# Moving the correlation between chunks of the feed-forward matmuls, and reordering VectorE around it

### Which function is being tuned?

```python
def attention(Q, K, V):                       # 32 rows of 128 x 1024, 8 heads; K = V = ctx
    corr = ifft(fft(q) * conj(fft(k))).real   # along the 128 positions, per channel
    w, idx = top_k(corr, 9)                   # the nine best delays of each channel
    w = softmax(w)
    return sum(w[i] * v[min(pos + idx[i], 127)] for i in range(9))
def ffn(x, A, B, Wr):                         # 64 experts of rank 16, the 16 best of each position
    G = softmax over the top 16 of x @ Wr.T, 0 elsewhere
    return einsum(h * G, B) * 2.0, with h = einsum('nd,krd->nkr', x, A)
x = x + attention(layernorm(x), ctx, ctx)
x = x + ffn(layernorm(x), A, B, Wr)
```

### Which lines change?

On TensorE the correlation of zf, with the matmul of KO behind it, moves: in s = 0 from behind h groups 2 and 1 to between them, in s = 1 from behind the first half of y to its sixth chunk of eight. On VectorE the sum x2 comes ahead of the product we, the sum of zf ahead of the product wo, and the gate product of h group 1 behind choose_delays. No arithmetic is added or taken away.

```diff
--- before.py
+++ after.py
@@ -369,8 +369,10 @@
                                  (aw[0][:, c, lo:hi], aw[1][:, c, lo:hi]), c == 0, c == NC - 1)
                 last.then_inc(h_mm, 1)
 
-            def y_half(h, j):
+            def y_half(h, j, correlated=None):
                 for c in range(NC):
+                    if h == 0 and c == 5 and correlated is not None:
+                        correlate(correlated)
                     if h == 0 and c % 4 == 0:
                         pe.wait_ge(t_hi, 4 * j + c // 4 + 3)
                         pe.wait_ge(t_lo, 4 * j + c // 4 + 3)
@@ -396,6 +398,17 @@
                 three(P_Q[:, :], const("even_fwd"), pair(q_op), True, True).then_inc(q_mm, 1)
 
             start_unit(0)
+
+            def correlate(u):
+
+                pe.wait_ge(zc, u + 1)
+                pe.wait_ge(ke_r_out, u + 1)
+                pe.wait_ge(ke_i_out, u + 1)
+                for t in range(NT):
+                    last = nc.tensor.matmul(P_CORR[:, t * L:(t + 1) * L], zf[:, t * L:(t + 1) * L], corr_inv,
+                                            start=True, stop=True)
+                last.then_inc(corr_mm, 1)
+                three(P_KO[:, :], const("odd_fwd_v"), pair(c_op), True, True).then_inc(ko_mm, 1)
 
             def body(m, k, att, back, ffn, more):
                 i = 2 * m + k
@@ -453,24 +466,16 @@
                         after(pe, result, 2 * j)
                         pe.wait_ge(x2, 2 * i - 2 if back else 2 * ROWS)
                         h_group(2, j)
+                        if att:
+                            correlate(u)
                         h_group(1, j)
                     if ffn and s == 1:
                         if isinstance(m, int) and i == 2:
                             pe.wait_ge(lo_staged, len(jobs) - NC)
-                        y_half(0, j)
-                    if att:
-
-                        pe.wait_ge(zc, u + 1)
-                        pe.wait_ge(ke_r_out, u + 1)
-                        pe.wait_ge(ke_i_out, u + 1)
-                        for t in range(NT):
-                            last = nc.tensor.matmul(P_CORR[:, t * L:(t + 1) * L], zf[:, t * L:(t + 1) * L], corr_inv,
-                                                    start=True, stop=True)
-                        last.then_inc(corr_mm, 1)
-
-                        if not ffn:
-                            after(pe, ko_out, u)
-                        three(P_KO[:, :], const("odd_fwd_v"), pair(c_op), True, True).then_inc(ko_mm, 1)
+                        y_half(0, j, correlated=u if att else None)
+                    if att and not ffn:
+                        after(pe, ko_out, u)
+                        correlate(u)
                     if ffn and s == 0:
                         pe.wait_ge(x2, 2 * i - 1 if back else 2 * ROWS)
                         h_group(0, j)
@@ -800,24 +805,25 @@
                         dve.wait_ge(ke_r_out, u + 1)
                         dve.wait_ge(q_swapped, u + 1)
                         tt(zf[:, :], P_Q[:, :], ke_r[:, s, :], ALU.mult).then_inc(q_real, 1)
+                    if back:
+
+                        dve.wait_ge(out_mm, z + 1)
+                        dve.wait_ge(res_in[1 - k], 16 * (m + k))
+                        half = res[:, 1 - k, s * CH:(s + 1) * CH]
+                        tt(half, half, P_OUT[s][:, :], ALU.add).then_inc(x2, 1)
                     if prev:
                         after(dve, ze_lo, v)
                         dve.wait_ge(we_swapped, v + 1)
                         tt(we[:, :], P_WE[:, :], ke_r[:, 1 - s, :], ALU.mult).then_inc(e_real, 1)
+                    if att:
+                        dve.wait_ge(q_real, u + 1)
+                        dve.wait_ge(q_terms, u + 1)
+                        tt(zf[:, :], zf[:, :], qs[:, :], ALU.add).then_inc(zc, 1)
+                    if prev:
                         after(dve, zo_lo, v)
                         dve.wait_ge(wo_swapped, v + 1)
                         dve.wait_ge(ko_out, v + 1)
                         tt(wo[:, :], P_WO[:, :], ko_r[:, :], ALU.mult).then_inc(o_real, 1)
-                    if back:
-
-                        dve.wait_ge(out_mm, z + 1)
-                        dve.wait_ge(res_in[1 - k], 16 * (m + k))
-                        half = res[:, 1 - k, s * CH:(s + 1) * CH]
-                        tt(half, half, P_OUT[s][:, :], ALU.add).then_inc(x2, 1)
-                    if att:
-                        dve.wait_ge(q_real, u + 1)
-                        dve.wait_ge(q_terms, u + 1)
-                        tt(zf[:, :], zf[:, :], qs[:, :], ALU.add).then_inc(zc, 1)
                     for n in jobs_of(m, i, s, 0):
                         stage_lo(n)
                     if s == 1 and back:
@@ -828,11 +834,10 @@
                     if ffn and s == 0:
                         gates(j)
                         gate_h(2, j)
-                    if ffn and s == 0:
-                        gate_h(1, j)
                     if att:
                         choose_delays(u, P_CORR)
                     if ffn and s == 0:
+                        gate_h(1, j)
                         gate_h(0, j)
                     if ffn and s == 1:
                         add_up(0, j, k)
```

More of the change, by code:

```diff
@@ L802, in body @@
                         tt(zf[:, :], P_Q[:, :], ke_r[:, s, :], ALU.mult).then_inc(q_real, 1)
[L803 to L810, removed]
                     if back:
@@ L816, in body @@
                         tt(half, half, P_OUT[s][:, :], ALU.add).then_inc(x2, 1)
+                    if prev:
+                        after(dve, ze_lo, v)
+                        dve.wait_ge(we_swapped, v + 1)
+                        tt(we[:, :], P_WE[:, :], ke_r[:, 1 - s, :], ALU.mult).then_inc(e_real, 1)
                     if att:
@@ L820, in body @@
                         tt(zf[:, :], zf[:, :], qs[:, :], ALU.add).then_inc(zc, 1)
+                    if prev:
+                        after(dve, zo_lo, v)
+                        dve.wait_ge(wo_swapped, v + 1)
+                        dve.wait_ge(ko_out, v + 1)
+                        tt(wo[:, :], P_WO[:, :], ko_r[:, :], ALU.mult).then_inc(o_real, 1)
                     for n in jobs_of(m, i, s, 0):
```

### Where does the old version spend its time?

How to read it: one execution, slowest core, us unless ns; L and a number is a source line. 1 busy time by engine, 2 the same in 40 slices (tenths; PEclk the granted TensorE clock), 3 DMA queues, 4 the chain that set the end, 5 groups by cost and what they waited for, 6 DMA issues and landing times.

```text
span 1359.0 us, 24056 instructions
## 1 busy us (share of the span) xinstructions
PE 1244.8 (92%) x6464; PEld 1031.9 (76%) x6464; DVE 1081.3 (80%) x3492; ACT 982.5 (72%) x1762; POOL 824.5 (61%) x774
## 2 busy tenths in 40 slices
PE   2559999999999999999999999999999999999998
PEld 2337788778778877878877787888778788777886
DVE  6788888888888888888788878878887887888742
ACT  6767777777777777777777777777777877877630
POOL 2656576566557656656765765676576567557620
PEclk9969999999999999999999999999999999999999
DMA  6221111101111110111111011111101111110000
GB/s 201 97 86 55 63 63 40 63 23 62 62 62 62 39 62 23 62 62 62 62 39 62 23 62 62 62 62 39 62 23 62 62 62 60 40 58 28 32 32 31
DMA packets 29438, 77.04 MB, mean 57 GB/s; under 512 B 4320, under 2 KB 4448, under 8 KB 29408
## 3 DMA queue, kind: packets, MB, share of 16 engines
q1 hardware_dynamic: 29408, 76.69, 16.1%
HBM read 59.90 MB, written 16.78 MB: 56 GB/s over the span
## 4 chain that ended last, share of the span: by engine, by line
DVE 45%; PE 23%; issue 18%; ACT 12%; DVEq 1%; DMA 0%; SPq 0%; ACTq 0%; POOL 0%; POOLq 0%
PE bank L348 7%; DVE w L714 6%; PE bank L350 6%; PE bank L349 6%; DVE rest L701 5%; DVE rest L709 5%; DVE top L696 4%; DVE next L705 4%; ACT wo_s L489 3%; ACT qs L489 3%; DVE stats L687 3%; DVE t_lo L795 3%; DVE act_in L726 2%; PE bank L467 2%; DVE w L720 2%
## 5 line engine op out<-in xcount | busy, mean ns | idle before, releaser
L348 PE MATMUL bank<-aw_hi,t_hi 128*128 128x288 f32 (+1 forms) x768 | 252.5, 329 | 1.1 <-DVE t_lo L795 1.1
L350 PE MATMUL bank<-aw_hi,t_lo 128*128 128x288 f32 (+1 forms) x768 | 252.6, 329 | 0.0
L349 PE MATMUL bank<-aw_lo,t_hi 128*128 128x288 f32 (+1 forms) x768 | 252.4, 329 | 0.0
L650 POOL TENSOR_TENSOR qs<-qs,ke_i 128x512 f32<-128x512 f32 x64 | 82.7, 1293 | 276.6 <-ACT ke_i L554 276.6
L348 PE MATMUL bank<-bt_hi,t_hi 128*128 128x512 f32 x512 | 203.1, 397 | 1.7 <-DVE t_lo L795 1.1
L350 PE MATMUL bank<-bt_hi,t_lo 128*128 128x512 f32 x512 | 203.3, 397 | 0.0
L349 PE MATMUL bank<-bt_lo,t_hi 128*128 128x512 f32 x512 | 203.2, 397 | 0.0
L348 PEld LDWEIGHTS bank<-aw_hi,t_hi 128*128 128x128 f32 x768 | 144.7, 188 | 14.2 <-issue 1.3
L349 PEld LDWEIGHTS bank<-aw_lo,t_hi 128*128 128x128 f32 x768 | 144.7, 188 | 12.9
L350 PEld LDWEIGHTS bank<-aw_hi,t_lo 128*128 128x128 f32 x768 | 144.8, 188 | 11.5
L583 ACT ACTIVATE w<-bank,neg_max 128x128 f32<-128x128 f32 x256 | 73.0, 368 | 109.4 <-DVE rest L701 109.4
(11 more groups left out here) (113 smaller groups left out, 3459.9 us busy)
## 6 DMA issues: line engine op xcount, KB each, us to landing
xa<-x SPq DMA_DIRECT2D x32, 512.0 KB, 3.2
c<-ctx SPq DMA_DIRECT2D x64, 256.0 KB, 3.4
res<-x SPq DMA_DIRECT2D x32, 512.0 KB, 3.6
out<-y SPq DMA_DIRECT2D x32, 512.0 KB, 2.9
y<-b_t SPq DMA_DIRECT2D x10, 256.0 KB, 2.6
res<-a_t SPq DMA_DIRECT2D x6, 256.0 KB, 4.1
y<-a_t SPq DMA_DIRECT2D x5, 256.0 KB, 3.4
act_in<-a_t SPq DMA_DIRECT2D x5, 256.0 KB, 4.3
```

Of the source, the lines that this page charges most:

```text
L348: nc.tensor.matmul(dst, st[0], mv_[0], start=start, stop=False)
L349: nc.tensor.matmul(dst, st[0], mv_[1], start=False, stop=False)
L350: return nc.tensor.matmul(dst, st[1], mv_[0], start=False, stop=stop)
L650: tt(qs[:, :], qs[:, :], ke_i[:, s, :], ALU.mult).then_inc(q_terms, 1)
```

### How fast was the old version?

| | |
|---|---|
| time, median of 3 runs | 1358.38 us (1356.9 to 1360.94) |
| time of the profiled execution | 1360.85 us |
| its span | 1359.0 us |
| granted TensorE clock | 0.987 of full speed |
| TensorE matmul busy | 1244.8 us, 92% |
| VectorE busy | 1081.3 us, 80% |
| ScalarE busy | 982.5 us, 72% |
| GpSimd busy | 824.5 us, 61% |
| correlation (L467), 512 matmuls | 71.4 us, 285 ns each |
| w products (L714), 256 | 120.9 us, 526 ns each |
| TensorE before the w transposes (L414), from 300 to 1250 us | 34.0 us of waiting for w, 48 times, 1.0 us at most |

### Faster or slower?

The edit hardly moved the run time (+0.3%).

The changed kernel takes 1362.52 us (median of 8 runs, 1361.5 to 1366.98) against 1358.38 us before (8 runs as well): a ratio of 1.003, 95% interval 1.0021 to 1.0039, so slower by about 4 us. Its profiled execution took 1363.25 us, 2.4 us more than that of before.

What follows compares the result with a forecast made beforehand. The prediction took TensorE, almost without gaps except waits for w (about 1.6 us of a 39.7 us row), as the bound. Per row 0.25 - 0.2 us, about zero, over 30 rows; it gave 1357 us, range 1338 to 1371.

Steps and rivals of the forecast that it cites:

- The balance of a loop row: Main loop: s = 0 changes by about +0.2 to +0.3 us, s = 1 gains 0.1 to 0.3 us, about zero per row.
- w of s = 0 put 0.7 us earlier: Half s = 0: w comes some 0.7 us earlier and no longer binds; TensorE does.
- The mechanism behind both: VectorE shares something with GpSimd: the zf sum waits for we_s, then takes 0.56 us; w products meet GpSimd's run.
- over 30 rows within a few microseconds of before: Whole kernel: the row sum of 0.25 - 0.2 us, about zero, carried over 30 rows.
- its way to faster: Sum not held by we_s, or products slip between GpSimd's operations: 1.0 us a row, 1328 us; faster by over 0.3% 0.38.
- the waits for w: TensorE at the ends of halves: 1.00 us in s = 1, 0.41 (nearer 0.6) in s = 0; about 1.6 us a row.
- The strongest way to slower: s = 1 gains nothing, s = 0 stalls 0.8 us: 0.4 us a row, 1370 us; slower by over 0.3% 0.34.

### Why was the prediction wrong?

The prediction gave 1357 us, about no change, and a slightly better chance to faster than to slower. The kernel became 4 us slower, 0.3%.

**Main cause.** In the main loop the change gives and takes nearly the same. TensorE now stands about 0.8 us in s = 0 for zf (s = 0 from 19.65 to 19.98 us), and s = 1, where w comes earlier, shrinks from 20.06 to 19.74 us; over the loop (rows 4 to 29) the changed kernel gains 0.8 us. What makes it slower and not equal is the new place of x2 (the sum of res and the output of attention) on VectorE: it is ahead of zf's sum and waits for the load of res. In s = 0 of rows 30 and 31, behind the loop, the load lands 6.2 and 7.8 us into the half instead of about 5.8, TensorE stands 1.7 and 2.1 us, and the two halves take 21.2 and 21.6 us instead of 19.7: 3.5 us. With x2 of s = 0 alone put back behind the product wo these halves took 20.0 us and the kernel 1360.2 us, 2.3 us less.

**Why nothing was won.** With the correlation of s = 0 alone put back behind h group 1 the kernel took 1338.3 us, 24 us less than with the whole change and 1.5% less than before it: that one place spends more than all that the rest gains. By the trace before, the result of that correlation lay there for 1.15 us until VectorE turned to it. In s = 0 w comes 1.19 us earlier with the whole change and still 1.04 us earlier with the correlation put back.

**The balance of a loop row was right.** The prediction said that s = 0 would lose 0.2 to 0.3 us, with zf due 0.8 us late; it lost 0.33 us, with matmul starts 0.93 us apart where 0.13 is the pace (628.49, 629.42). It said that s = 1 would win 0.1 to 0.3 us; it won 0.32 us. A row of 39.7 us stayed 39.7 us. One term in it was too small, w of s = 0 put 0.7 us earlier and measured 1.19, but past the first 0.6 us TensorE no longer waits for w, so this changes nothing in the sum.

**The mechanism behind both was right.** The prediction read from the rows that a w product and the zf sum end just after an operation of GpSimd does, and took them to be held by it. With GpSimd's we_s held back until the sum is done, the sum takes 0.68 us instead of 1.02, and a w product that did not wait before takes 1.37 us as GpSimd's zo_lo now runs beside it. The Trainium skill, page "SBUF — State Buffer", section "SBUF: two separate sides", says that a VectorE operation with two SBUF inputs and a GpSimd operation that reads SBUF contend for a shared pair of ports, an exclusive lock which the one that starts first keeps for its whole instruction. The trace agrees: in row 30 the sum, both of whose inputs are in SBUF as those of GpSimd's wo_s are, asked at 1224.37 us, 0.01 us after wo_s had begun, and took 1.80 us instead of 0.68.

**The step that failed: "over 30 rows within a few microseconds of before".** It carried one row of the loop to all rows, and the loop has 26. So the cost of x2's new place, 3.5 us in the two rows behind the loop, was put at nothing, and no reason was given. The idle stretch of VectorE was there, but x2 has an operand that is not: before, x2 stood 8 us into the half, behind wo, and never waited for the load; now it could start 4.3 us into the half and waits for the load in 31 halves, 49.1 us in all. In the loop the wait ends before GpSimd's we_s would let the sum start anyway, so it is free, but by half a microsecond only (0.47 us in the row shown). The prediction did not look at when the load lands.

**The figure did not follow from the sum either.** A loss of 0.25 us and a gain of 0.2 us in each of 30 rows make 1.5 us of loss, 1360 us; the stated 1357 us lies on the other side of before, with no term that leads there. The low end of the range, 1338 us, is also above the 1328 us that the prediction itself gave for its way to faster. That the measured time lies inside the range is in part luck: the loss came from rows for which the sum had no term.

**A premise that cost nothing here but would mislead.** The prediction took the waits for w as what an earlier correlation can give back. In s = 0 it could give back almost none of it: with the correlation at its old place the new order of VectorE alone had w there in time, and that half took 19.09 us. In s = 1 before, VectorE did wait 0.47 us for the correlation; how much of the 0.32 us won there comes from the early correlation and how much from VectorE's new order, no run separates.

**The strongest way to slower was a different one.** It was that s = 1 gains nothing (1370 us). s = 1 gained in every row of the loop.

**What stays open.** The medians differ by 4.1 us, the two profiled executions by 2.4 us. In the latter the two are level to 0.04 us where the loop begins (the changed kernel came 1.1 us earlier to its first transposes of w and lost that again at a lower clock in row 3), the loop gains 0.8 us, rows 30 and 31 cost 3.4 us, and 0.2 us are won behind them. When the load lands differs between executions: 7.8 us into the half of row 31 with the change, 6.0 us with we_s held back besides. Why it lands later in the last two rows was not tried. It was issued 0.4 to 0.6 us after the store of y there, which is no explanation by itself, as it was 0.63 us in the row of the loop shown; in row 31 it took 6 us to land, against a median of 3.8.

### What carries over to other kernels?

An operation that is moved into an idle stretch brings all its waits along: look up when each operand lands before it is put ahead of work that others wait for. Moving a consumer forward pays only as far as its operand is ready; here TensorE had 3 us of other work (h group 1) that covered the late zf, and giving that cover up cost 24 us. Before a producer is moved forward, look whether its consumer waits for it at all: here VectorE came to the correlation of s = 0 1.15 us after it was done. Where two engines hold one another up, the end of the long run of the one sets when the other's last small operations can end, and a delay given to the first comes back there.

### What did the runs show that was not expected?

In row 3 of the profiled execution after the change the granted clock was 0.50 (1.2 of 2.4 GHz) from 144 to 147 us, and the eight transposes of act_in took 1.92 us; before it was 1.00 in the same stretch and they took 1.04 us. In both TensorE had waited 2.1 us for w just ahead of it, so the drop is not tied to the change by anything shown here. It cost about 1.1 us once: the half took 21.11 us, and 19.98 us with x2 put back, where the clock stayed at 1.00.

The w products show how small the room is: 120.9 us of busy time before, 142.9 us with the change, 145.3 us with the correlation of s = 0 put back, 134.4 us with x2 put back, 176.2 us with we_s held back, for the same 256 instructions.
